# Second FFN: the mean of x taken from row sums, the inverse deviation applied behind the shared expert's and the router's products

## The chip, the cores and the metric

The kernel runs on the 8 cores of one Trainium2 chip. Each core takes one batch element of 128 rows and does the whole computation for it; the cores exchange nothing. The metric is the device time in microseconds of the slowest core. TensorE (PE) multiplies, VectorE (DVE), ScalarE (ACT) and GpSimd (POOL) do the rest, and the SyncE queue (SP) issues the weight transfers.

## What is computed

Four stages on x (128 rows, 256 features), each added to x with a gain tanh(g), each on a layer norm of x: softmax cross attention, a dense-computed mixture of 8 experts (GELU), a sigmoid cross attention, and a mixture of 64 experts with a shared expert (SiLU). The last two, cut:

```python
# third stage: sigmoid attention over the context, on _layernorm(x)
x = jnp.einsum('bdn,bdm->bnm', Q, K) / sqrt(dk)
score = jax.nn.sigmoid(x)
out = jnp.einsum('bvn,bnm->bvm', V, score)
# fourth stage: x is again _layernorm(x); E, I, K = (64, 176, 6)
router_logits = x @ gate_w.T
probs = jax.nn.softmax(router_logits, axis=-1)
topk_w, topk_idx = jax.lax.top_k(probs, K)
topk_w = topk_w / jnp.sum(topk_w, axis=-1, keepdims=True)
h = jax.nn.silu(jnp.einsum('th,eih->tei', x, experts_w1))
y = jnp.einsum('tei,ehi->teh', h, experts_w2)
routed_out = jnp.einsum('teh,te->th', y, combine)
g, u = jnp.split(x @ shared_gate_up.T, 2, axis=-1)
shared_out = jax.nn.silu(g) * u @ shared_down.T
x = x + jnp.tanh(g_ffn[1]) * (routed_out + shared_out)
```

The layer norm is (x - m) / sqrt(v + 1e-5) over the 256 features of a row.

## The kernel before

All experts are computed for all rows, in units of 512 hidden columns: 16 units for the first FFN, 22 for the second, and the shared expert between them (352 hidden columns for the gate and as many for the up half, padded to three chunks of 128 each). Per unit TensorE makes the up products (`up`, float32, L258), ScalarE the activation, and VectorE scales it by the router's weight of each row (`scale`, L589). The down products need two rounded parts of the hidden values (`hid_hi`, rounded by ScalarE at L415, and `hid_lo`, the remainder, by VectorE at L531) and of the weights (`split`, L405 and L521); L293 and L295 multiply them. Up products run two units ahead of down products, over three PSUM banks `ps_up`. The order on every engine is written out by hand, and semaphores join the engines; each engine does its list strictly in order.

Activations of the second FFN are kept with features on the partitions, so both statistics of a row lie along the free dimension there. The stage between the FFNs goes so. VectorE normalizes x into `xn` (L505). TensorE runs five products on zeros (`keep_warm(WARM_NORM2)`, L228) while it waits, then the scores (L370). ScalarE takes two sigmoids (L465). TensorE multiplies the read-out onto x in straight form (`ps_m`, L375), then in turned form (`ps_up[0]`, L379). VectorE takes the statistics of the straight x (`statistics`, L499 and L500), GpSimd the inverse root (`root`, L207), and TensorE spreads both over the partitions by transposing a repeated column (`spread_norm`, L233 and L236). ScalarE copies the turned x out (`keep_turned`, L437), VectorE subtracts the mean (`xc_t`, L512) and multiplies by the inverse deviation (`xt`, L516, one instruction for each half k). Then TensorE does the shared expert's gate half (`up_shared_part(0)`, L270), the router's logits (`gate(1)`, L316), the up half, unit 16, the transposition of the router's weights (L389), unit 17, and the shared down products (`down_shared`, L293 and L295).

On VectorE the router is: largest logit, `neg_max` (`shift1`), after ScalarE's Exp (L474) the choice of six (`choose`, from L558), and the weights `comb1` (L574). Then it multiplies the shared activation with the up half (L654), copies the turned weights (`comb1_t`, L659), and forms `hid_lo`. ScalarE loads another function table at L460, L467 (Exp) and L475 (Silu), and between them rounds weights (`upper_weights`).

Of the kernel before, what the change touches and what calls it, by code (L numbers as in the profile page):

```python
# [9 lines left out]
ALU = mybir.AluOpType  # L10
# [38 lines left out]
WARM_START, WARM_SCORE0, WARM_SOFTMAX0, WARM_NORM1, WARM_NORM2, WARM_NORM3 = 7, 2, 6, 4, 5, 2  # L49
# [29 lines left out]
def flamingo_kernel(nc, pack, b2, w_up, w_down, w_sh_up, w_sh_down, out):  # L79
    with ExitStack() as stack:  # L80
# [19 lines left out]
        xr_t = sb("xr_t", [P, KD, S])  # L100
        xc_t = sb("xc_t", [P, KD, S])
# [48 lines left out]
        def bank(name):  # L150
# [15 lines left out]
            sem(n) for n in ("x_ready", "x_turned", "x_kept", "mean_spread", "rstd_spread"))  # L166
        score0_done, max_ready, probs_ready, probs_turned, probs_t_ready, read0_done = (
# [57 lines left out]
        def _(pe):  # L225
# [4 lines left out]
            def spread_norm(n):  # L230
# [3 lines left out]
                                    ).then_inc(mean_spread, 1)  # L234
                pe.wait_ge(rstd_ready, n + 1)
# [26 lines left out]
            def up_shared_part(part):  # L262
                pe.wait_ge(sh_up_in, 16)
                dst = free_bank(SHARED_PLACE + part)
                for c in range(SH_CHUNKS):
                    for k in range(KD):
                        first = part * SH_PAD + c * P
                        if part == 0 and c == 0:
                            first_use(1, k)
                        m = nc.tensor.matmul(dst[:, c * S:(c + 1) * S], sh_up_sb[:, k, first:first + P],  # L270
                                             xt[:, k, :], start=k == 0, stop=k == KD - 1)
# [41 lines left out]
            def gate(layer):  # L313
                dst = (ps_m[:, 0:E0], ps_o[1][:, D:D + E1])[layer]
                for k in range(KD):
                    m = nc.tensor.matmul(dst, xt[:, k, :], gate_sb[layer][:, k, :], start=k == 0,  # L316
# [26 lines left out]
            spread_norm(1)  # L343
# [20 lines left out]
            for h in range(KD):  # L364
                nc.tensor.matmul(ps_up[0][:, h * S:(h + 1) * S], xs[:, h * P:(h + 1) * P], ident[:], start=h == 0,
                                 stop=False)
            keep_warm(WARM_NORM2)
# [5 lines left out]
            for k in range(KD):  # L373
                pe.wait_ge(score1_ready, k + 1)
                m = nc.tensor.matmul(ps_m[:, 0:D], ctx_tg[:, k, :], score1[:, k, :], start=False, stop=k == KD - 1)  # L375
            m.then_inc(read1_done, 1)
            for k in range(KD):
                for h in range(KD):
                    m = nc.tensor.matmul(ps_up[0][:, h * S:(h + 1) * S], score1[:, k, h * P:(h + 1) * P],  # L379
                                         ctx_tg[:, k, :], start=False, stop=k == h == KD - 1)  # L380
            m.then_inc(x_turned, 1)
            spread_norm(3)

            up_shared_part(0)
            gate(1)
            up_shared_part(1)
            up(FIRST1)
# [12 lines left out]
        def _(act):  # L400
# [27 lines left out]
            def silu(at, task, chunks):  # L428
                act.wait_ge(up_done, task + 1)
                if at >= SHARED_PLACE + 2:  # L430
                    act.wait_ge(scaled, at - SHARED_PLACE - 1)
                nc.scalar.activation(act_sb[:, at % 2, 0:chunks, :].rearrange("p c s -> p (c s)"),  # L432
                                     ps_up[task % 3][:, 0:chunks * S], ACT.Silu).then_inc(act_done, 1)
# [297 lines left out]
```

## Time and profile before

| what | us |
|---|---|
| median of 3 runs | 154.96 (154.34 to 156.59) |
| profiled execution, its own time | 154.38 |
| its span on the slowest core (core 7) | 152.6 |
| spans of the eight cores | 151.3 to 152.6 |
| TensorE busy | 144.3 (95%) |
| VectorE busy | 107.9 (71%) |
| ScalarE busy | 91.2 (60%) |
| GpSimd busy | 4.8 (3%) |

The page follows one execution on the slowest core. Line numbers are those of the kernel before. In a timeline row the first number is the start in microseconds from the span's start, the second how long the instruction took, or a group of like ones from the first start to the last end; what stands in brackets is idle time of the engine just before and what ended it. A float32 product shows as two records of TensorE (`x2`), a transposition as one; products are pipelined, so a record's duration overlaps those of its neighbours. The chain of work that ended last lies on TensorE for 91% of the span.

### The profile page before, as it was taken

The page shows a single profiled execution, that of the slowest core. Times are in us where ns is not written, and L with a number is a line of the kernel's source. Part 1 is how long each engine was busy: PE and PEld are TensorE (multiplying, and loading weights), DVE is VectorE, ACT ScalarE, POOL GpSimd, SP SyncE. Part 2 cuts the span into 40 slices and gives each one's busy share as a digit, 9 for nine tenths or more (in the row PEclk, how much of TensorE's full clock was granted, in tenths as well). Part 3 has the DMA queues.
Part 4 walks back from the last instruction along what each step waited for, and adds up shares of the span by engine and source line. Part 5 has one row for each costly group of instructions (what it writes and reads, how often), then busy time and mean ns, then how long its engine had stood idle before and what let it go on. Part 6 is the DMA issues. An engine that isn't in the chain of part 4 may idle for free.

```text
span 152.6 us, 2911 instructions; the slowest of 8 cores (151.3 to 152.6 us)
## 1 busy us (share of the span) xinstructions
PE 144.3 (95%) x1109; PEld 137.1 (90%) x1109; DVE 107.9 (71%) x185; ACT 91.2 (60%) x165; POOL 4.8 (3%) x14
## 2 busy tenths in 40 slices
PE   7687999999999999989799999999999999999992
PEld 7675999999999999978699999999999999999982
DVE  1146599879787785657459977887678876788752
ACT  3035696666776666573659767765677656776330
POOL 2011300000000000001100000000000000000000
PEclk9999999999999999999999999999999999999999
DMA  4999999999999999999999999999999999400001
GB/s 124 222 300 307 319 339 348 301 352 343 337 324 335 305 293 327 317 348 340 337 336 341 321 334 338 314 300 294 305 351 339 329 336 347 171 0 0 4 0 34
DMA packets 11838, 42.01 MB, mean 275 GB/s; under 512 B 1320, under 2 KB 1712, under 8 KB 11824
## 3 DMA queue, kind: packets, MB, share of 16 engines
q1 hardware_dynamic: 11664, 41.67, 83.6%
q10 hardware_dynamic: 160, 0.16, 0.4%
q8 instruction: 9, 0.15, 0.3%
q14 instruction: 5, 0.04, 0.1%
HBM read 41.69 MB, written 0.13 MB: 274 GB/s over the span
## 4 chain that ended last, share of the span: by engine, by line
PE 91%; DMA 3%; DVE 2%; issue 1%; ACT 0%; POOL 0%; DVEq 0%
PE ps_up L258 45%; PE ps_o L293 13%; PE ps_o L295 7%; PE ps_o L282 6%; PE ps_o L283 5%; PE ps_o L284 5%; DMA packed<-in_pack 3%; PE ps_up L228 2%; PE ps_up L270 2%; PE ps_a L325 1%; PE ps_m L375 1%; PE ps_o L330 1%; PE ps_up L379 1%; PE ps_m L363 0%; PE ps_o L337 0%
## 5 line engine op out<-in xcount | busy, mean ns | idle before, releaser
L258 PE MATMUL ps_up<-xt,up_sb 128*128 128x128 f32 x608 | 73.9, 275 | 0.5 <-DVE xt L516 0.5
L258 PEld LDWEIGHTS ps_up<-xt,up_sb 128*128 128x128 f32 x608 | 71.0, 192 | 1.6 <-issue 0.7
L521 DVE TENSOR_TENSOR split<-down_sb,split 128x1024 fp32r<-128x1024 f32 x38 | 46.3, 1219 | 3.7 <-ACT split L405 3.6
L405 ACT ACTIVATE split<-down_sb 128x1024 fp32r<-128x1024 f32 x38 | 40.0, 1056 | 7.4 <-DMA down_sb<-in_w_down 7.3
L293 PE MATMUL ps_o<-split,hid_hi 128*128 128x512 f32 x84 | 31.9, 414 | 0.0
L531 DVE TENSOR_TENSOR hid_lo<-hid,hid_hi 128x512 fp32r<-128x512 f32 (+1 forms) x39 | 26.7, 684 | 1.5 <-ACT hid_hi L415 0.9
L432 ACT ACTIVATE act_sb<-ps_up 128x512 f32<-128x512 f32 (+1 forms) x23 | 13.6, 593 | 21.0 <-PE ps_up L258 21.0
L589 DVE TENSOR_TENSOR hid<-act_sb,comb_t 128x512 f32<-128x512 f32 x22 | 15.2, 691 | 13.9 <-ACT act_sb L432 13.9
L424 ACT ACTIVATE hid<-ps_up,packed 128x128 f32<-128x128 f32 x64 | 18.3, 373 | 9.6 <-PE ps_up L258 9.6
L295 PE MATMUL ps_o<-split,hid_lo 128*128 128x256 f32 x84 | 23.4, 279 | 0.0
L282 PE MATMUL ps_o<-split,hid_hi 128*128 128x256 f32 x68 | 20.4, 300 | 0.1
L284 PE MATMUL ps_o<-split,hid_lo 128*128 128x256 f32 x68 | 19.2, 282 | 0.0
L283 PE MATMUL ps_o<-split,hid_hi 128*128 128x256 f32 x68 | 19.2, 282 | 0.0
L293 PEld LDWEIGHTS ps_o<-split,hid_hi 128*128 128x128 f32 x84 | 15.8, 189 | 2.8
L295 PEld LDWEIGHTS ps_o<-split,hid_lo 128*128 128x128 f32 x84 | 15.9, 189 | 0.0
L415 ACT ACTIVATE hid_hi<-hid 128x512 fp32r<-128x512 f32 (+1 forms) x23 | 14.2, 616 | 2.6 <-PE ps_o L295 1.5
L282 PEld LDWEIGHTS ps_o<-split,hid_hi 128*128 128x128 f32 x68 | 12.9, 190 | 0.8 <-issue 0.7
L283 PEld LDWEIGHTS ps_o<-split,hid_hi 128*128 128x128 f32 x68 | 12.9, 190 | 0.0
L284 PEld LDWEIGHTS ps_o<-split,hid_lo 128*128 128x128 f32 x68 | 12.9, 189 | 0.0
L539 DVE CAST hid_hi<-hid 128x512 fp32r<-128x512 f32 x16 | 6.8, 424 | 4.5 <-ACT hid L424 1.9
L228 PE MATMUL ps_up<-zeros 128*128 128x128 f32 x48 | 8.7, 346 | 1.1 <-DVE zeros L597 1.1
L228 PEld LDWEIGHTS ps_up<-zeros 128*128 128x128 f32 x48 | 8.3, 259 | 1.1 <-DVE zeros L597 1.1
(115 smaller groups left out, 64.7 us busy)
## 6 DMA issues: line engine op xcount, KB each, us to landing
up_sb<-in_w_up SPq DMA_DIRECT2D x38, 512.0 KB, 19.1
down_sb<-in_w_down SPq DMA_DIRECT2D x38, 512.0 KB, 19.2
sh_up_sb<-in_w_sh_up SPq DMA_DIRECT2D x1, 768.0 KB, 20.0
sh_down_sb<-in_w_sh_down SPq DMA_DIRECT2D x1, 384.0 KB, 19.8
packed<-in_pack SPq DMA_DIRECT2D x1, 256.0 KB, 4.7
packed<-in_pack SPq DMA_DIRECT2D x1, 238.0 KB, 5.1
packed<-in_pack ACTq DMA_DIRECT2D x1, 144.0 KB, 4.9
out_x<-packed SPq DMA_DIRECT2D x1, 128.0 KB, 1.7
```

Of the source, the lines that this page charges most:

```text
L228: nc.tensor.matmul(ps_up[2][:, 0:P], zeros[:], zeros[:], start=True, stop=True)
L258: m = nc.tensor.matmul(dst[:, c * S:(c + 1) * S], up_sb[:, v % UP_SLOTS, k, c * P:(c + 1) * P], xt[:, k, :], start=k == 0, stop=k == KD - 1)
L282: nc.tensor.matmul(dst, hi, weights[:, 0, cols], start=start and c == 0, stop=False)
L283: nc.tensor.matmul(dst, hi, weights[:, 1, cols], start=False, stop=False)
L284: m = nc.tensor.matmul(dst, lo, weights[:, 0, cols], start=False, stop=stop and c == CHUNKS - 1)
L293: nc.tensor.matmul(dst[:].rearrange("p (h d) -> p h d", h=2), hi, weights[:, :, cols], start=start and c == 0, stop=False)
L295: m = nc.tensor.matmul(dst[:, D:2 * D], lo, weights[:, 0, cols], start=False, stop=stop and c == chunks - 1)
L405: nc.scalar.activation(split[:, v % SPLIT_SLOTS, 0, :], down_sb[:, v % DOWN_SLOTS, :], ACT.Copy).then_inc(w_hi, 1)
L424: m = nc.scalar.activation(hid[:, v % 2, c, :], ps_up[v % 3][:, c * S:(c + 1) * S], ACT.Gelu_apprx_tanh, bias=packed[:, col:col + 1])
L521: nc.vector.tensor_tensor(split[:, slot, 1, :], down_sb[:, v % DOWN_SLOTS, :], split[:, slot, 0, :].bitcast(F32), ALU.subtract).then_inc(w ...
L531: nc.vector.tensor_tensor(hid_lo[:, slot, 0:chunks, :], hid[:, at % 2, 0:chunks, :], hid_hi[:, slot, 0:chunks, :].bitcast(F32), ALU.subtra ...
L589: nc.vector.tensor_tensor(hid[:, at % 2], act_sb[:, at % 2], comb1_t[:].unsqueeze(1).broadcast_to([P, CHUNKS, S]), ALU.mult).then_inc(scal ...
```

## The change

The shared expert and the router no longer wait for the normalized x. They multiply `xc_t`, x less its mean, and the inverse deviation is applied behind the products: to the gate half (a new VectorE instruction into `gate_half`), to the shared activation (another, in place, which stands for the up half), and to the logits as `scale` of Exp and in `neg_max`. The expert units still multiply `xt`, the product of `xc_t` and the inverse deviation, now from an SBUF copy `rstd_on_all`.

The mean no longer comes from the statistics of the new x. It is put together in `ps_o[0]` of three terms: the old x's mean, and for each k the row sums of the sigmoids (`accum_out` of L465) times the scaled context, `ctx_tg_mean`. ScalarE copies it to `mean_on_all`, and VectorE subtracts it from the turned x straight from PSUM; the copy of the turned x is gone. The straight form of the read-out comes last of each k. Two of the five products on zeros remain. TensorE's order becomes router, gate half, transposition of the inverse deviation, up half, unit 16. ScalarE rounds unit 17's weights before it saves x.

In the diff below the parts of TensorE, ScalarE and VectorE follow one another. Not shown is that `up_shared_part` and `gate(1)` take `xc_t` in place of `xt`, and that `ctx_tg_mean`, which is `ctx_tg` / 256, is made beside `ctx_tg` in the first FFN.

```diff
-WARM_START, WARM_SCORE0, WARM_SOFTMAX0, WARM_NORM1, WARM_NORM2, WARM_NORM3 = 7, 2, 6, 4, 5, 2
+WARM_START, WARM_SCORE0, WARM_SOFTMAX0, WARM_NORM1, WARM_NORM2 = 7, 2, 6, 4, 2
...
+            pe.wait_ge(var_ready, 3)
+            nc.tensor.matmul(ps_o[0][:, 0:S], mean_var[:, 0:1].broadcast_to([P, P]), ident[:], start=True, stop=False)
             keep_warm(WARM_NORM2)
...
             for k in range(KD):
+                last = k == KD - 1
                 pe.wait_ge(score1_ready, k + 1)
-                m = nc.tensor.matmul(ps_m[:, 0:D], ctx_tg[:, k, :], score1[:, k, :], start=False, stop=k == KD - 1)
-            m.then_inc(read1_done, 1)
-            for k in range(KD):
+                mean = nc.tensor.matmul(ps_o[0][:, 0:S], score_sum[:, k:k + 1].broadcast_to([P, P]),
+                                        ctx_tg_mean[:, k, :], start=False, stop=last)
+                if last:
+                    mean.then_inc(mean_spread, 1)
                 for h in range(KD):
                     m = nc.tensor.matmul(ps_up[0][:, h * S:(h + 1) * S], score1[:, k, h * P:(h + 1) * P],
-                                         ctx_tg[:, k, :], start=False, stop=k == h == KD - 1)
-            m.then_inc(x_turned, 1)
-            spread_norm(3)
-
+                                         ctx_tg[:, k, :], start=False, stop=last and h == KD - 1)
+                if last:
+                    m.then_inc(x_turned, 1)
+                m = nc.tensor.matmul(ps_m[:, 0:D], ctx_tg[:, k, :], score1[:, k, :], start=False, stop=last)
+            m.then_inc(read1_done, 1)
+            pe.wait_ge(x_low_ready, 1)
+            gate(1)
             up_shared_part(0)
-            gate(1)
+            spread_deviation(3)
             up_shared_part(1)
+            pe.wait_ge(xt_ready, 2 * KD)
             up(FIRST1)
...
-                nc.scalar.activation(act_sb[:, at % 2, 0:chunks, :].rearrange("p c s -> p (c s)"),
-                                     ps_up[task % 3][:, 0:chunks * S], ACT.Silu).then_inc(act_done, 1)
+                src = ps_up[task % 3][:, 0:chunks * S]
+                if at == SHARED_PLACE:
+                    act.wait_ge(gate_ready, 1)
+                    src = gate_half[:].rearrange("p c s -> p (c s)")
...
-                nc.scalar.activation(score1[:, k, :], ps_turn[k][:, 0:D], ACT.Sigmoid, scale=float(S) ** -0.5
-                                     ).then_inc(score1_ready, 1)
+                nc.scalar.activation(score1[:, k, :], ps_turn[k][:, 0:D], ACT.Sigmoid, scale=float(S) ** -0.5,
+                                     accum_out=score_sum[:, k:k + 1]).then_inc(score1_ready, 1)
             nc.scalar.preload_act_table(ACT.Exp)
-            keep_turned(3)
+            act.wait_ge(mean_spread, 2)
+            nc.scalar.activation(mean_on_all[:], ps_o[0][:, 0:S], ACT.Copy).then_inc(mean_kept, 1)
+            for u in range(FIRST1 + 1, FIRST1 + LEAD):
+                upper_weights(u)
             act.wait_ge(var_ready, 4)
             nc.scalar.activation(xs, ps_m[:, 0:D], ACT.Copy).then_inc(x_saved, 1)
-            for u in range(FIRST1 + 1, FIRST1 + LEAD):
-                upper_weights(u)
...
-                nc.scalar.activation(pext[1][:, 0:E1], ps_o[1][:, D:D + E1], ACT.Exp, bias=neg_max[:]).then_inc(expo_ready, 1)
+                nc.scalar.activation(pext[1][:, 0:E1], ps_o[1][:, D:D + E1], ACT.Exp, bias=neg_max[:], scale=rstd[:]
+                                 ).then_inc(expo_ready, 1)
...
-                nc.vector.tensor_scalar(neg_max[:], row_max[:], -1.0, None, ALU.mult).then_inc(shifted_ready, 1)
+                dve.wait_ge(rstd_ready, 4)
+                nc.vector.tensor_scalar(neg_max[:], row_max[:], -1.0, rstd[:], ALU.mult, ALU.mult
+                                        ).then_inc(shifted_ready, 1)
...
+            dve.wait_ge(x_turned, 2)
+            dve.wait_ge(mean_kept, 1)
+            nc.vector.tensor_tensor(xc_t[:], ps_up[0][:, 0:D].rearrange("p (k s) -> p k s", k=KD),
+                                    mean_on_all[:].unsqueeze(1).broadcast_to([P, KD, S]), ALU.subtract
+                                    ).then_inc(x_low_ready, 1)
             dve.wait_ge(read1_done, 1)
-            normalize_turned(3, ps_m[:, 0:D])
+            statistics(ps_m[:, 0:D])
             shift1()
+            dve.wait_ge(rstd_spread, 2)
+            link(nc.vector.tensor_copy(rstd_on_all[:], ps_b[:, 0:S]))
+            dve.wait_ge(x_low_ready, 1)
+            for k in range(KD):
+                nc.vector.tensor_tensor(xt[:, k, :], xc_t[:, k, :], rstd_on_all[:], ALU.mult).then_inc(xt_ready, 1)
+            rstd_chunks = rstd_on_all[:].unsqueeze(1).broadcast_to([P, SH_CHUNKS, S])
+            dve.wait_ge(up_done, SHARED_PLACE + 1)
+            nc.vector.tensor_tensor(gate_half[:], ps_up[SHARED_PLACE % 3][:, 0:SH_PAD].rearrange(
+                "p (c s) -> p c s", c=SH_CHUNKS), rstd_chunks, ALU.mult).then_inc(gate_ready, 1)
             route1()
             dve.wait_ge(act_done, SHARED_PLACE + 1)
+            shared_act = act_sb[:, SHARED_PLACE % 2, 0:SH_CHUNKS, :]
+            nc.vector.tensor_tensor(shared_act, shared_act, rstd_chunks, ALU.mult).then_inc(act_scaled, 1)
+            dve.wait_ge(act_scaled, 1)
             dve.wait_ge(up_done, SHARED_PLACE + 2)
```

## Rows read from the trace of the kernel before

**Rows 1.** The page, the span in 40 slices: TensorE busy and granted clock, tenths

```profile
PE   7687999999999999989799999999999999999992
PEclk9999999999999999999999999999999999999999
```

**Rows 2.** The timeline of the boundary: start, duration, engine, line, operation

```profile
69.64 0.41 DVE L505 TENSOR_SCALAR xn<-packed,mean_var,rstd 128x256 f32<-128x256 f32 x1 [0.66 <-POOL rstd L207]
...
70.44 0.60 PE L370 MATMUL ps_a<-packed,xn 128*128 128x256 f32 x2
...
71.50 0.38 ACT L465 ACTIVATE score<-ps_b 128x256 f32<-128x256 f32 x1
...
71.60 1.10 PE L375 MATMUL ps_m<-score,ctx_tg 128*128 128x256 f32 x4
...
71.91 1.28 ACT L467 ACT_TABLE_LOAD   x1
...
72.54 1.05 PE L379 MATMUL ps_up<-ctx_tg,score 128*128 128x128 f32 x8
...
72.74 0.43 DVE L499 BATCH_NORM_STATS2 stats<-ps_m 128x6 f32<-128x256 f32 x1 [0.69 <-PE ps_m L375]
...
73.48 0.55 POOL L207 TENSOR_TENSOR rstd<-mean_var,minus_half 128x1 f32<-128x1 f32 x1 [3.88 <-DVE mean_var L500]
...
73.63 0.38 ACT L437 ACTIVATE xr_t<-ps_up 128x256 f32<-128x256 f32 x1 [0.44 <-PE ps_up L379]
...
74.05 0.42 DVE L512 TENSOR_TENSOR xc_t<-xr_t,ps_a 128x256 f32<-128x256 f32 x1 [0.64 <-ACT xr_t L437]
...
74.51 0.48 DVE L516 TENSOR_TENSOR xt<-xc_t,ps_b 128x128 f32<-128x128 f32 x2
```

**Rows 3.** The timeline from the first shared products to unit 16's down products

```profile
74.95 1.58 PE L270 MATMUL ps_up<-xt,sh_up_sb 128*128 128x128 f32 x12 [0.54 <-DVE xt L516]
...
76.36 0.56 PE L316 MATMUL ps_o<-packed,xt 128*128 128x64 f32 x4
...
77.73 1.28 ACT L475 ACT_TABLE_LOAD   x1
...
77.75 0.23 DVE L558 MAX8 top<-pext 128x8 f32<-128x66 f32 x1 [0.38 <-ACT pext L474]
...
78.15 1.95 PE L258 MATMUL ps_up<-xt,up_sb 128*128 128x128 f32 x16
...
78.89 0.29 DVE L574 TENSOR_SCALAR comb<-chosen,row_inv 128x128 f32<-128x128 f32 x1
...
79.03 0.49 ACT L432 ACTIVATE act_sb<-ps_up 128x384 f32<-128x384 f32 x1
...
79.55 0.56 DVE L654 TENSOR_TENSOR hid<-ps_up,act_sb 128x384 f32<-128x384 f32 x1 [0.38 <-ACT act_sb L432]
...
79.93 0.27 PE L389 MATMUL ps_a<-ident,comb 128*128 128x128 f32 x1
...
80.24 0.29 DVE L659 COPY comb_t<-ps_a 128x128 f32<-128x128 f32 x1
...
80.77 0.56 DVE L531 TENSOR_TENSOR hid_lo<-hid,hid_hi 128x384 fp32r<-128x384 f32 x1 [0.23 <-ACT hid_hi L415]
...
81.25 0.68 DVE L589 TENSOR_TENSOR hid<-act_sb,comb_t 128x512 f32<-128x512 f32 x1
...
81.75 0.47 PE L293 MATMUL ps_o<-sh_split,hid_hi 128*128 128x512 f32 x1
...
82.98 0.68 DVE L531 TENSOR_TENSOR hid_lo<-hid,hid_hi 128x512 fp32r<-128x512 f32 x1
...
84.57 0.47 PE L293 MATMUL ps_o<-split,hid_hi 128*128 128x512 f32 x1
```

**Rows 4.** The timeline of the first softmax: an activation with a sum

```profile
9.69 0.49 ACT L446 ACTIVATE probs<-masked,neg_max,score_scale 128x128 f32<-128x128 f32 x1 [3.17 <-DVE neg_max L615]
...
10.09 0.18 ACT L446 ACTIVATION_READ_ACCUMULATOR probs<-masked,neg_max,score_scale 128x1 f32 x1
```

More of the change, by code:

```diff
@@ L100, in flamingo_kernel @@
         xr_t = sb("xr_t", [P, KD, S])
+        rstd_on_all = sb("rstd_on_all", [P, S])
+        mean_on_all = sb("mean_on_all", [P, S])
+        score_sum = sb("score_sum", [P, KD])
+        ctx_tg_mean = sb("ctx_tg_mean", [P, KD, S])
+        gate_half = sb("gate_half", [P, SH_CHUNKS, S])
         xc_t = sb("xc_t", [P, KD, S])
@@ L166, in flamingo_kernel @@
             sem(n) for n in ("x_ready", "x_turned", "x_kept", "mean_spread", "rstd_spread"))
+        mean_kept, x_low_ready, gate_ready, act_scaled = (
+            sem(n) for n in ("mean_kept", "x_low_ready", "gate_ready", "act_scaled"))
         score0_done, max_ready, probs_ready, probs_turned, probs_t_ready, read0_done = (
@@ L228, in keep_warm, with spread_mean @@
                     nc.tensor.matmul(ps_up[2][:, 0:P], zeros[:], zeros[:], start=True, stop=True)
-            def spread_norm(n):
+            def spread_mean(n):
                 pe.wait_ge(var_ready, n + 1)
@@ L234, in spread_norm, with spread_deviation @@
                                     ).then_inc(mean_spread, 1)
+            def spread_deviation(n):
                 pe.wait_ge(rstd_ready, n + 1)
@@ L267, in up_shared_part @@
                         first = part * SH_PAD + c * P
-                        if part == 0 and c == 0:
-                            first_use(1, k)
                         m = nc.tensor.matmul(dst[:, c * S:(c + 1) * S], sh_up_sb[:, k, first:first + P],
-                                             xt[:, k, :], start=k == 0, stop=k == KD - 1)
+                                             xc_t[:, k, :], start=k == 0, stop=k == KD - 1)
                 m.then_inc(up_done, 1)
@@ L315, in gate @@
                 for k in range(KD):
-                    m = nc.tensor.matmul(dst, xt[:, k, :], gate_sb[layer][:, k, :], start=k == 0,
+                    m = nc.tensor.matmul(dst, (xt, xc_t)[layer][:, k, :], gate_sb[layer][:, k, :], start=k == 0,
                                          stop=k == KD - 1)
@@ L342, in _ @@
             m.then_inc(x_turned, 1)
-            spread_norm(1)
+            spread_mean(1)
+            spread_deviation(1)
             up(0)
@@ L431, in silu @@
                     act.wait_ge(scaled, at - SHARED_PLACE - 1)
-                nc.scalar.activation(act_sb[:, at % 2, 0:chunks, :].rearrange("p c s -> p (c s)"),
-                                     ps_up[task % 3][:, 0:chunks * S], ACT.Silu).then_inc(act_done, 1)
+                src = ps_up[task % 3][:, 0:chunks * S]
+                if at == SHARED_PLACE:
+                    act.wait_ge(gate_ready, 1)
+                    src = gate_half[:].rearrange("p c s -> p (c s)")
+                nc.scalar.activation(act_sb[:, at % 2, 0:chunks, :].rearrange("p c s -> p (c s)"), src, ACT.Silu
+                                     ).then_inc(act_done, 1)
             def keep_turned(n):
@@ L638, in _ @@
                     link(nc.vector.tensor_tensor(xs, ps_a[:, 0:D], xs, ALU.add))
-                    nc.vector.tensor_scalar(ctx_tg[:], ctx_t, tanh_g[:, 1:2], None, ALU.mult
+                    link(nc.vector.tensor_scalar(ctx_tg[:], ctx_t, tanh_g[:, 1:2], None, ALU.mult))
+                    nc.vector.tensor_scalar(ctx_tg_mean[:], ctx_tg[:], 1.0 / D, None, ALU.mult
                                             ).then_inc(ctx_tg_ready, 1)
```

## The prediction

> **What bounds the kernel now.** I read the page first: the slices of the span, to see where TensorE rests and at what clock. It is busy 9 tenths or more in nearly every slice from the fifth to the last but one, with one dip in slices 18 to 20, the boundary between the two FFNs, and the granted clock is 9 tenths or more in every slice [rows 1], so 2.4 GHz throughout. Then the timeline of that boundary, engine by engine [rows 2], to see which step follows which; then the timeline of the first products of the second FFN [rows 3], to see how much lead each of TensorE's inputs has over it. What the reader is to see: in the boundary TensorE waits for the other engines, after 74.95 us it does not any more. So an edit is worth what it moves the start of this unbroken stream forward, less what it adds to the stream, less any new wait in it.
>
> The boundary as it is, in [rows 2]: the second attention's input xn is done at 69.64 + 0.41 = 70.05; the score products start at 70.44; the second sigmoid is at 71.50; the read-out products L375 start at 71.60, the turned ones L379 end at 72.54 + 1.05 = 73.59. Then ScalarE copies the turned x (0.38, to 74.01), VectorE subtracts the mean (0.42, to 74.47) and multiplies by the inverse deviation (two of 0.24 each in a pair of 0.48), and the first product L270 starts at 74.95. From 73.59 to 74.95 are 1.36 us.
>
> The slack behind it, in [rows 3]: the shared down products start at 81.75. They need hid_lo of the shared expert, done at 80.77 + 0.56 = 81.33. A product starts about 0.15 after its last input (xt k=0 done near 74.79, product at 74.95 [rows 2, 3]), so this input could have served a start at 81.48. The slack is only 0.27 us. This number decides the case.
>
> **The change, part by part.** *Warm products.* Five become two, and one product (the mean of the old x) comes in. A full float32 product of 128 columns is two records of 0.117 us (12 records from 74.95 to 76.36 [rows 3]). Net 2 products fewer, 0.47 us: the score products could be issued at 70.44 - 0.47 = 69.97, so now they wait for xn at 70.05 and start at about 70.20. After a restart the first product is some 0.06 longer (L375: three gaps of 0.22 and one last of 0.38 make 1.04, the row has 1.10 [rows 2]), so the gain is 0.17 us.
>
> *Row sums of the sigmoids.* The trace has one activation with a sum, L446 [rows 4]: 0.49 us, and a read of the accumulator of 0.18 that ends 0.09 after it (10.27 against 10.18). For the sigmoid I take 0.02 + 0.09 = 0.11 late; the bounds are 0 (were it hidden) and 0.18 + 0.09 = 0.27 (were nothing overlapped). Read-out then starts at 71.60 - 0.17 + 0.11 = 71.54.
>
> *Mean products and the new order.* Per k now: 2 records of the mean, 4 turned, 2 of 256 columns (0.22 each): 0.70 + 0.44 = 1.14. Block k=0 covers the second sigmoid (done near 71.83). Block k=1 starts at 71.54 + 0.06 + 1.14 = 72.74. The mean's product ends at 72.74 + 0.12 + 0.27 = 73.13, the last turned one at 72.74 + 0.58 + 0.27 = 73.60, against 73.59 before: the four added records cost 0.47, and that the two large ones of k=1 go behind (0.44) pays for them. The straight read-out is done at 74.04 instead of 72.70, which delays the statistics by 1.3 us; nothing in the stream's start needs them any more.
>
> *Mean's copy.* ScalarE loads the exponential's table first: 1.28 us from about 71.86, to 73.14 [rows 2]. The copy takes at most the 0.38 of L437, to 73.56, hidden behind the turned products until 73.60.
>
> *Removed from the path.* The copy of x and the multiplication: 0.38 + 0.03 + 0.28 + 0.04 = 0.73. VectorE subtracts from 73.64 to 74.06, and the router product starts at 74.21. Against 74.95 the stream is **0.74 us** earlier.
>
> *Inside the stream.* Router 0.39 (76.36 to the next part), shared part 0 in 1.41, then the deviation's transposition: 0.11 of TensorE (L389, the same form; it takes about one record of the stream), part 1 in 1.40 (as the 12 records before 78.15), the first expert unit in 1.78 (78.15 to 79.93), transposition 0.11, second unit 1.71. Starts: router 74.21, part 0 74.60, deviation 76.01, part 1 76.12, unit 16 77.52, L389 79.30, unit 17 79.41, shared down products 81.12. Lead before waits: 0.74 - 0.11 = **0.63 us**.
>
> *The inverse deviation.* Statistics and GpSimd's root took 72.74 to 73.48 + 0.55 = 74.03 [rows 2]; the same 1.29 from 74.08 ends at 75.37, ahead of the transposition's place at 76.01: hidden. GpSimd does nothing else there. Waiting behind it on VectorE is only the logit shift. From the logits (76.36 + 0.56) to Silu's table load at 77.73 were 0.81 [rows 3]; all of that after 75.37, and 0.1 for the new per-row scale of Exp (a quarter of the 0.38 of L437, an estimate), ends at 76.28, the load at 77.56, before the gate half that Silu needs. The rounding of unit 17's weights, which ScalarE now does ahead of the copy of x, is at most four of L437's 0.38, 1.52 (1024 columns against 256), from 73.56 to 75.08: hidden too. What it holds up, the saved x, is wanted only at the end.
>
> *VectorE's new chain.* Transposition done at 76.01 + 0.27 = 76.28. Copy of it 0.29 (L659): 76.32 to 76.61. Two multiplications, 0.48: to 77.12; unit 16 could start at 77.27 and wants 77.52, so 0.25 us of cover is left. Gate half 0.56 (L654's size, also from PSUM), starting 0.08 inside its predecessor (81.25 against 81.33): 77.04 to 77.60. Silu 0.49 fits beside the routing. Routing, 77.75 to 78.89 + 0.29 = 1.43 before [rows 3]: 77.52 to 78.95; its transposition wants it at 79.30, cover 0.3. The added scaling of the activation 0.56: 78.87 to 79.43. The hidden product 0.56: 79.47 to 80.03. From its end to hid_lo's start was 80.77 - 80.11 = 0.66, with ScalarE's rounding between: 80.69, done at 81.25. Two operations of 0.56 and a copy of 0.29 are added, and the chain still ends 0.08 before the old one.
>
> *Where they meet.* hid_lo at 81.25 allows a start at 81.40; TensorE is there at 81.12. It waits 0.28 us and is left with 81.75 - 81.40 = **0.35 us**. The next down products need hid_lo at 82.98 + 0.68 = 83.66 (now 83.58), and start at 84.57 (now 84.22): 0.6 us of cover, so no second wait. Later units lie as before. The SP queue isn't moved; its issues follow TensorE and VectorE by tenths.
>
> The profiled execution took 154.38 us (span 152.6 and 1.8 around it); less 0.35 is 154.0. The median of the runs is 154.96, 0.6 above the profiled one; less 0.35 it is 154.6, which I give.
>
> A rule that speaks against the change: the Trainium skill, "ScalarE: Activation LUTs", section "What ACT_TABLE_LOAD costs", has about 1.28 us for a load and 1.38 more of drain, 2.66 per switch. The row first: load at 77.73 for 1.28, next activation at 79.03, 0.02 after it [rows 3]. By the row the mean's copy starts at 73.14, by the rule at 74.5.
>
> **The rivals.** *The lead is kept whole.* If VectorE's chain is 0.28 shorter than summed, no wait arises: 0.63 us, 154.3. For it: operations that overlap more than 0.08. Against: each step has a semaphore between. Two in ten.
>
> *The chain ends later and the kernel is slower.* The place is the shared down products. The point is 0.35 us more than my sum (hid_lo after 81.60). The accumulator's read at its upper bound gives 0.16, the three overlaps of 0.08 not had 0.24, a mean copy that ends after the turned products some 0.1: together 0.5, so 154.96 + 0.15 = 155.1; twice that miss is 155.6. For it: six dependent steps. Against: all but the scaling in place have a row of their own size. Two in ten.
>
> *The table load drains.* Were 1.38 us added behind a load, the mean's copy would start at 74.52, the subtraction 1.2 us later than forecast, and the kernel take 154.6 + 1.2 = 155.8. The rows at 77.73 and 79.03 exclude nearly all of it: one in a hundred. That is what the skill's rule above would give.
>
> *The clock falls.* With three fewer warm products and a new wait, TensorE rests about 0.3 us ahead of the scores. Were the granted clock 1.2 GHz for one unit of some 3.2 us (81.75 to 84.57 is 2.8 [rows 3]), that unit would take up to 3 us longer: 157.6. Against: the old boundary had gaps too, and the clock stayed [rows 1]. Three in a hundred.
>
> **How the numbers follow.** The forecast has 0.56, the kept lead 0.20, the late chain 0.20, the drain 0.01, the clock 0.03. The gains run from 0.63 to -0.6 without the clock; the accumulator and overlaps move the sum 0.4 either way, and the medians of three runs lie in 154.3 to 156.6. That gives 153.8 to 155.6. About 2% (3.1 us) is what a measurement of this kernel can tell from no change. Only the clock reaches that: slower 0.03, faster 0.01 (no sum gives 3 us), within 0.96.
>
> **What would show it.** Right: the router product about 0.7 us after the last turned product's end, near 74.2; the deviation's transposition without a wait; no gap ahead of unit 16; a gap of 0.2 to 0.4 ahead of the shared down products, released by VectorE's hid_lo; the accumulator's reads 0.18 each. Wrong: a gap ahead of unit 16 or of the routing's transposition (then the multiplication or the gate half is late), the mean's copy ending after the turned products, or granted clock under 1.00 between 67 and 85 us.

## The result and the profile after

The changed kernel takes 153.54 us (median, 153.26 to 155.67), the kernel before in the same comparison 154.42 us. The ratio is 0.9963, with a 95% interval from 0.9947 to 0.9978: 0.57 us less, between 0.34 and 0.82. The forecast was 0.35 less and, with 0.96, a change of under 2%; the measured 0.37% is one. The forecast time of 154.6 us stood on the first three runs of the kernel before (154.96 us); the ratio makes 154.39 us of these. The median of 153.54 us itself lies 0.26 under the forecast range (153.8 to 155.6), because the kernel before came out 0.54 lower in this comparison too. Runs in which some cores had a lower granted clock and took much longer (171.9 to 173.4 us at 0.85, for the kernel before with two products on zeros) are left out of every ratio. The profiled execution's span is 151.7 us against 152.6. Spans and granted clocks of three of its cores, core 4 the one profiled:

```profile
core 3: 151.6 us, clock 0.998
core 4: 151.7 us, clock 1.000
core 5: 150.5 us, clock 1.000
```

The clock stayed at 2.4 GHz. The timeline of the boundary in the changed kernel, start and duration in us, with the changed kernel's line numbers (L372 is the first straight product, which puts x into `ps_m`, L529 is xn, L382 are the scores, L487 the sigmoids, L388 the mean's products, L393 the turned read-out, L489 the table load, L491 the mean's copy, L679 the subtraction, L324 the router, L278 the shared up products):

```profile
67.93 0.70 PE L372 MATMUL ps_m<-packed,ident 128*128 128x256 f32 x2 [0.65 <-DVE packed L605]
...
69.23 0.41 DVE L529 TENSOR_SCALAR xn<-packed,mean_var,rstd 128x256 f32<-128x256 f32 x1 [0.66 <-POOL rstd L214]
...
69.70 0.70 PE L382 MATMUL ps_a<-packed,xn 128*128 128x256 f32 x2
...
70.43 0.38 ACT L487 ACTIVATE score<-ps_a 128x256 f32<-128x256 f32 x1 [2.78 <-PE ps_a L382]
...
70.71 0.19 ACT L487 ACTIVATION_READ_ACCUMULATOR score<-ps_a 128x1 f32 x1
...
71.05 0.46 PE L388 MATMUL ps_o<-ctx_tg_mean,score_sum 128*128 128x128 f32 x2 [0.22 <-ACT score L487]
...
71.36 1.28 ACT L489 ACT_TABLE_LOAD   x1
...
72.45 0.61 PE L393 MATMUL ps_up<-ctx_tg,score 128*128 128x128 f32 x4
72.65 0.28 ACT L491 ACTIVATE mean_on_all<-ps_o 128x128 f32<-128x128 f32 x1
...
73.10 0.42 DVE L679 TENSOR_TENSOR xc_t<-ps_up,mean_on_all 128x256 f32<-128x256 f32 x1 [1.45 <-PE ps_up L393]
...
73.58 0.66 PE L324 MATMUL ps_o<-packed,xc_t 128*128 128x64 f32 x4
...
74.07 1.56 PE L278 MATMUL ps_up<-xc_t,sh_up_sb 128*128 128x128 f32 x12
```

And two rows of the kernel before that [rows 2] don't have, the first straight product (L363) and the first sigmoid:

```profile
68.34 0.70 PE L363 MATMUL ps_m<-packed,ident 128*128 128x256 f32 x2 [0.65 <-DVE packed L579]
...
71.07 0.38 ACT L465 ACTIVATE score<-ps_a 128x256 f32<-128x256 f32 x1 [3.39 <-PE ps_a L370]
```

The first straight product of x stands at 67.93 here and at 68.34 in the kernel before. From it the first sigmoid is 2.50 us away (2.73 before), the read-out 3.12 (3.26 in [rows 2]), the stream's first product 5.65 (6.61 in [rows 3]). The copy of x and the multiplication are gone between 73.06, the end of the turned products, and 73.58. The next fence is the same timeline up to unit 16's down products (L246 the inverse deviation's transposition, L686 its copy, L689 `xt`, L692 the gate half, L697 the added scaling, L700 the hidden product, L555 `hid_lo`, L301 down products):

```profile
75.46 0.27 PE L246 MATMUL ps_b<-ident,rstd 128*128 128x128 f32 x1
...
75.57 1.50 PE L278 MATMUL ps_up<-xc_t,sh_up_sb 128*128 128x128 f32 x12
...
75.77 0.29 DVE L686 COPY rstd_on_all<-ps_b 128x128 f32<-128x128 f32 x1 [0.63 <-PE ps_b L246]
76.10 0.49 DVE L689 TENSOR_TENSOR xt<-xc_t,rstd_on_all 128x128 f32<-128x128 f32 x2
76.51 0.55 DVE L692 TENSOR_TENSOR gate_half<-ps_up,rstd_on_all 128x384 f32<-128x384 f32 x1
...
76.91 1.95 PE L268 MATMUL ps_up<-xt,up_sb 128*128 128x128 f32 x16
...
78.11 0.29 DVE L600 TENSOR_SCALAR comb<-chosen,row_inv 128x128 f32<-128x128 f32 x1
78.31 0.55 DVE L697 TENSOR_TENSOR act_sb<-act_sb,rstd_on_all 128x384 f32<-128x384 f32 x1
...
78.70 0.27 PE L407 MATMUL ps_a<-ident,comb 128*128 128x128 f32 x1
...
78.89 0.56 DVE L700 TENSOR_TENSOR hid<-ps_up,act_sb 128x384 f32<-128x384 f32 x1
...
79.49 0.52 ACT L433 ACTIVATE hid_hi<-hid 128x384 fp32r<-128x384 f32 x1 [1.81 <-DVE hid L700]
...
80.11 0.56 DVE L555 TENSOR_TENSOR hid_lo<-hid,hid_hi 128x384 fp32r<-128x384 f32 x1 [0.46 <-ACT hid_hi L433]
...
80.82 0.47 PE L301 MATMUL ps_o<-sh_split,hid_hi 128*128 128x512 f32 x1
...
82.33 0.69 DVE L555 TENSOR_TENSOR hid_lo<-hid,hid_hi 128x512 fp32r<-128x512 f32 x1
...
83.64 0.48 PE L301 MATMUL ps_o<-split,hid_hi 128*128 128x512 f32 x1
```

TensorE has no gap ahead of unit 16 (76.91) nor ahead of the routing's transposition (78.70). The one new wait is ahead of the shared down products: unit 17's sixteen records begin at 78.81 and took 1.71 before (from L389 to the shared down products 1.82 in [rows 3], less 0.11 for L389), so they are through at 80.52; `hid_lo` ends at 80.11 + 0.56 = 80.67, and the products start at 80.82: a wait of 0.30. The profile marks no idle time there, because a record's duration overlaps the next; the runs below test it. So 0.96 us of lead at the stream's start, 0.82 at the transposition (78.70 - 67.93 = 10.77 against 11.59), and 0.52 us behind the wait (12.89 against 13.41). From there to the end nothing changes, as E below shows.

The two distances that I use from here on, both from the first straight product of x: **S** to the first shared down product, and **E** to the start of the last down product of all. S and E are 13.41 and 81.22 us before, 12.89 and 80.71 after. E ends at these rows, of the kernel before (core 7) and of the changed one (core 4):

```profile
149.56 0.28 PE L284 MATMUL ps_o<-split,hid_lo 128*128 128x256 f32 x1
```

```profile
148.65 0.28 PE L292 MATMUL ps_o<-split,hid_lo 128*128 128x256 f32 x1
```

All eight cores have them within 0.06 us, though the point they start from lies between 66.77 and 68.34 us in these two executions.

### The profile page after: what moved, and what is told of

Read it like the earlier page. It is cut to its first block, busy times and chain, and to the rows that moved or that the text cites. A ratio compares the mean times of both kernels' runs of the same rounds, so it can differ in the third digit from the quotient of the medians.

```text
span 151.7 us, 2917 instructions; the slowest of 8 cores (150.5 to 151.7 us)
## 1 busy us (share of the span) xinstructions
PE 143.5 (95%) x1108; PEld 135.3 (89%) x1108; DVE 109.3 (72%) x189; ACT 90.9 (60%) x167; POOL 4.8 (3%) x14
## 4 chain that ended last, share of the span: by engine, by line
PE 82%; DMA 10%; DVE 2%; SPq 2%; ACT 1%; issue 1%; DVEq 0%
PE ps_up L268 40%; PE ps_o L301 13%; DMA down_sb<-in_w_down 10%; PE ps_o L303 7%; PE ps_o L290 6%; PE ps_o L291 5%; PE ps_o L292 5%; PE ps_up L278 2%; SPq L192 1%; DVE split L545 1%; ACT split L423 1%; SPq L196 1%; PE ps_up L393 1%; DVE hid_lo L555 0%; PE ps_m L372 0%
## 5 line engine op out<-in xcount | busy, mean ns | idle before, releaser
L301 PE MATMUL ps_o<-split,hid_hi 128*128 128x512 f32 x84 | 31.9, 414 | 0.0
L555 DVE TENSOR_TENSOR hid_lo<-hid,hid_hi 128x512 fp32r<-128x512 f32 (+1 forms) x39 | 26.7, 685 | 1.7 <-ACT hid_hi L433 1.2
L454 ACT ACTIVATE act_sb<-ps_up 128x512 f32<-128x512 f32 x22 | 13.1, 597 | 20.7 <-PE ps_up L268 20.7
L301 PEld LDWEIGHTS ps_o<-split,hid_hi 128*128 128x128 f32 x84 | 15.8, 189 | 2.8
L235 PE MATMUL ps_up<-zeros 128*128 128x128 f32 x42 | 7.0, 323 | 1.1 <-DVE zeros L623 1.1
L235 PEld LDWEIGHTS ps_up<-zeros 128*128 128x128 f32 x42 | 6.5, 237 | 1.1 <-DVE zeros L623 1.1
```

The lines of the kernel that those rows point to most:

```text
L301: nc.tensor.matmul(dst[:].rearrange("p (h d) -> p h d", h=2), hi, weights[:, :, cols], start=start and c == 0, stop=False)
L555: nc.vector.tensor_tensor(hid_lo[:, slot, 0:chunks, :], hid[:, at % 2, 0:chunks, :], hid_hi[:, slot, 0:chunks, :].bitcast(F32), ALU.subtra ...
```

## The experiments

The products on zeros are called warm products here. "Scaling" is the multiplication of the shared activation by the inverse deviation, in place. Kernels with the scaling left out or doubled, with the extra operation or without the row sums give another output; they serve to measure.

| kernel | S | E | E less the changed kernel's | ratio of time to the kernel before |
|---|---|---|---|---|
| before | 13.41 | 81.22 | +0.51 | 1 |
| changed | 12.89 | 80.71 | 0 | 0.9963 (0.9947 to 0.9978) |
| before, two warm products | 13.18 | 80.98 | +0.27 | 1.0009 (0.9981 to 1.0037) |
| before, one more operation | 13.73 | 81.53 | +0.82 | |
| before, shared down later | | 81.25 | +0.54 | |
| changed, no scaling in place | 12.59 | 80.39 | -0.32 | |
| changed, scaling twice | 13.48 | 81.29 | +0.58 | 1.0037 (0.9984 to 1.0089) |
| changed, shared down later | | 80.40 | -0.31 | 0.9945 (0.9924 to 0.9966) |
| changed, scaling on GpSimd | 13.22 | 81.05 | +0.34 | 0.9964 (0.9939 to 0.9989) |
| changed, no warm products | 12.88 | 80.70 | -0.01 | 0.9979 (0.9949 to 1.0008) |
| changed, straight read-out first | 13.32 | 81.13 | +0.42 | |
| changed, no row sums | 12.79 | 80.61 | -0.10 | |

S and E are medians over the cores, good to 0.01 us (over cores 0 to 3 for the last two, since cores 4 to 7 had a granted clock of 0.84 over the span there). Where the shared down products come later, S is no longer the same distance and is left out. The ratios can't tell 0.3 us, which is 0.2% of the time; S and E tell 0.05 us: in each row they agree within 0.02 and 0.08 us over the cores. The marks ahead of an edit repeat too: the router starts at 5.64 or 5.65 in every version of the changed kernel in this table whose edit lies behind it. Therefore the verdicts below go by S and E.

**Is the wait on hid_lo real?** Its chain one operation shorter:

```diff
-            nc.vector.tensor_tensor(shared_act, shared_act, rstd_chunks, ALU.mult).then_inc(act_scaled, 1)
-            dve.wait_ge(act_scaled, 1)
```

> The changed kernel without the in-place scaling of the shared activation (left out: the up half of the shared expert keeps an unscaled product, so the output differs). Measure: from the first straight product of x at the boundary to the first shared down product, 13.41 us before the change and 12.89 after it. My theory, that TensorE waits for hid_lo there by 0.30 us: VectorE's chain gets about 0.5 us shorter, the wait goes, and the stage takes 12.89 - 0.30 = 12.59 us; the time falls by 0.3 us and no more. Rival, that TensorE has no wait on this chain and the rest of the gain is lost elsewhere: stage stays at 12.89.

S is 12.59, as expected of the wait. The timeline of core 0:

```profile
80.83 0.56 DVE L555 TENSOR_TENSOR hid_lo<-hid,hid_hi 128x384 fp32r<-128x384 f32 x1 [0.21 <-ACT hid_hi L433]
...
81.83 0.47 PE L301 MATMUL ps_o<-sh_split,hid_hi 128*128 128x512 f32 x1
```

`hid_lo` ends at 81.39, 0.44 us ahead of the product, which follows its predecessors without rest. The chain got 0.60 shorter, 0.30 of which is seen.

And one operation longer:

```diff
             dve.wait_ge(act_scaled, 1)
+            nc.vector.tensor_tensor(shared_act, shared_act, rstd_chunks, ALU.mult).then_inc(act_scaled, 1)
+            dve.wait_ge(act_scaled, 2)
```

> The changed kernel with the in-place scaling of the shared activation done twice (the output differs by that factor). My theory: the chain already decides, so all of one dependent 384-column operation, 0.56 + 0.03, is seen: stage 12.89 + 0.59 = 13.48 us, time +0.6 against the changed kernel, about equal to the kernel before. Rival, that there is still cover: less than 0.3 us is seen.

S is 13.48: all 0.59 is seen. The timeline of core 0 names the releaser:

```profile
81.04 0.56 DVE L555 TENSOR_TENSOR hid_lo<-hid,hid_hi 128x384 fp32r<-128x384 f32 x1 [0.46 <-ACT hid_hi L433]
...
81.75 0.47 PE L301 MATMUL ps_o<-sh_split,hid_hi 128*128 128x512 f32 x1 [0.65 <-DVE hid_lo L555]
```

**How much cover had the old chain?** In the kernel before:

```diff
+            shared_act = act_sb[:, SHARED_PLACE % 2, 0:SH_CHUNKS, :]
+            link(nc.vector.tensor_tensor(shared_act, shared_act, xt[:, 0, :].unsqueeze(1).broadcast_to([P, SH_CHUNKS, S]),
+                                         ALU.mult))
             dve.wait_ge(up_done, SHARED_PLACE + 2)
```

> The kernel before with one added 384-column multiplication, in place on the shared activation, ahead of its product with the up half (the output differs). My theory, that the old chain had 0.27 us of cover ahead of the shared down products: of the 0.59 us added about 0.3 are seen, stage 13.41 + 0.3 = 13.7 us. Rival, no cover: 14.0. Rival, much cover: 13.41.

S is 13.73, 0.32 more, of 0.59 added. So the cover was 0.27 us, the number that the prediction took from [rows 3]. On core 0:

```profile
81.38 0.56 DVE L531 TENSOR_TENSOR hid_lo<-hid,hid_hi 128x384 fp32r<-128x384 f32 x1 [0.46 <-ACT hid_hi L415]
...
82.09 0.47 PE L293 MATMUL ps_o<-sh_split,hid_hi 128*128 128x512 f32 x1
```

From the end of `hid_lo` (81.94) to the product are 0.15 us, as in the changed kernel.

**How much of the gain is the count of warm products?** The kernel before with that constant alone:

```diff
-WARM_START, WARM_SCORE0, WARM_SOFTMAX0, WARM_NORM1, WARM_NORM2, WARM_NORM3 = 7, 2, 6, 4, 5, 2
+WARM_START, WARM_SCORE0, WARM_SOFTMAX0, WARM_NORM1, WARM_NORM2, WARM_NORM3 = 7, 2, 6, 4, 2, 2
```

> The kernel before with two products on zeros ahead of the scores instead of five, nothing else. My theory: the scores start when xn is there, 0.35 us earlier or less (the changed kernel had them 0.33 earlier and the sigmoid 0.23 earlier), so the stage is 0.2 to 0.3 us shorter, about 13.15 us, at a granted clock of 1.00. So up to a half of the measured gain of the change is this one constant. Rival, that the products on zeros hold the clock: the granted clock in the boundary falls below 1.00 and the kernel is slower by some us.

The scores start 1.77 us after the first straight product instead of 2.10, the sigmoid 2.50 instead of 2.73, and S and E fall by 0.23 and 0.24. The granted clock is 1.00 in the boundary. Of the 0.51 us of the change about 0.24 are this constant, for the first sigmoid is at 2.50 in the changed kernel too; the mean out of row sums, the new order and the late scaling together give 0.27. The time itself showed nothing (ratio 1.0009, 0.9981 to 1.0037); the interval holds the 0.9984 that 0.24 us make.

None at all, in the changed kernel:

```diff
-WARM_START, WARM_SCORE0, WARM_SOFTMAX0, WARM_NORM1, WARM_NORM2 = 7, 2, 6, 4, 2
+WARM_START, WARM_SCORE0, WARM_SOFTMAX0, WARM_NORM1, WARM_NORM2 = 7, 2, 6, 4, 0
```

> The changed kernel with no products on zeros ahead of the scores. They end before xn is there, so nothing is gained or lost: stage 12.89 us. Rival, the clock: with the longer rest of TensorE the granted clock falls below 1.00 after the boundary and the time rises by up to 3 us.

S is 12.88, E 80.70, and the granted clock 1.00 on all eight cores from 66 to 82 us. Neither gain nor loss: the remaining two are through when xn is (four records at 0.117 us each from 69.14 give 69.61, and xn is done at 69.64), and the clock does not hang on them. The rival of the clock falls for this boundary.

**What does the row sum cost?**

```diff
-                nc.scalar.activation(..., ACT.Sigmoid, scale=float(S) ** -0.5,
-                                     accum_out=score_sum[:, k:k + 1]).then_inc(score1_ready, 1)
+                nc.scalar.activation(..., ACT.Sigmoid, scale=float(S) ** -0.5
+                                     ).then_inc(score1_ready, 1)
```

> The changed kernel without the row sums of the sigmoids (the mean's products multiply another column, so the mean is wrong). My theory: the accumulator's read delays the read-out products by 0.09 us (0.62 against 0.53 us from the first sigmoid's start to the first product), so the stage is 0.1 us shorter: 12.8. Rival, that the read is hidden: 12.89; that both reads stand in the path: 12.5.

The mean's products multiply another column here, which the diff above leaves out, so the mean is wrong; their number and size stay. The read-out starts 3.03 us after the first straight product instead of 3.12, S and E are 0.10 less. One read of the accumulator is in the path, less what it overlaps; the second hides behind the products of k=0.

**What is the new order within k worth?** The straight products first again, as in the kernel before:

```diff
                 pe.wait_ge(score1_ready, k + 1)
+                m = nc.tensor.matmul(ps_m[:, 0:D], ctx_tg[:, k, :], score1[:, k, :], start=False, stop=last)
+                if last:
+                    m.then_inc(read1_done, 1)
                 mean = nc.tensor.matmul(...)
...
-                m = nc.tensor.matmul(ps_m[:, 0:D], ctx_tg[:, k, :], score1[:, k, :], start=False, stop=last)
-            m.then_inc(read1_done, 1)
```

> The changed kernel with the straight read-out products first in each k again, ahead of the mean's and the turned ones. My theory: the turned x is ready two records of 256 columns later (0.44 us); the router product starts 0.44 us later, 6.09 us after the first straight product of x against 5.65; the down stage sees it all, since the chain shifts with it: 13.33 us, nearly all of the change's gain gone. Rival: ScalarE's copy of the mean or the table load sets the start, and less than 0.2 is seen.

The router starts 6.08 us after the first straight product, 0.43 later, and S and E follow by 0.43 and 0.42. Without this order the change would have left 0.09 of its 0.51 us. The statistics come earlier here and S and E are later by the router's whole delay, so the statistics are off the path.

**Can the wait be filled?** The order of TensorE alone is changed, in both kernels:

```diff
             up(FIRST1 + 1)
+            up(FIRST1 + 2)
             down_shared()
-            for v in range(FIRST1 + 2, UNITS):
+            down1(FIRST1)
+            for v in range(FIRST1 + 3, UNITS):
```

> The changed kernel with unit 18's up products ahead of the shared down products; all work is kept. My theory: TensorE fills its 0.30 us wait with work, so the time falls by 0.3 us below the changed kernel: 0.9945 of the kernel before. In place of the stage I read the start of unit 16's down products after the first straight product of x: 16.23 before, 15.71 after the change, 15.41 here. Rival, that unit 16's down products then wait for their own hid_lo (15.09 + 0.15 after the change): no wait by 0.15 us, if this margin is less the gain is partial.

> The kernel before with unit 18's up products ahead of the shared down products. My theory: no wait was there, so nothing is gained: unit 16's down products start 16.23 us after the first straight product of x, as before. Rival, that the order itself is worth something: 15.9.

In the changed kernel E falls by 0.31, to 80.40, the value without the scaling (80.39): the wait is filled whole. The intermediate mark that I had named, the start of unit 16's down products, moved by 0.22 only (15.49 against 15.71, 15.41 expected), and in the kernel before it moved 0.11 the wrong way (16.34 against 16.23) while E stayed (81.25 against 81.22). So in this order the mark comes about 0.1 later in both kernels; why was not tested, and E is the one to go by. TensorE's rows in the changed kernel with this order, core 0:

```profile
79.17 3.74 PE L268 MATMUL ps_up<-xt,up_sb 128*128 128x128 f32 x32
82.66 0.47 PE L301 MATMUL ps_o<-sh_split,hid_hi 128*128 128x512 f32 x1
...
83.78 0.40 PE L301 MATMUL ps_o<-split,hid_hi 128*128 128x512 f32 x1
```

Units 17 and 18 follow one another for 3.49 us, 79.17 to 82.66, without a gap. The ratio is 0.9945 (0.9924 to 0.9966), the lowest of the kernels on that chip; it fits E (0.82 us under the kernel before, 0.9947), but its interval overlaps that of the change.

**Can GpSimd do the scaling?**

```diff
             root(3)
+            pool.wait_ge(gate_ready, 1)
+            pool.wait_ge(act_done, SHARED_PLACE + 1)
+            pool.tensor_tensor(shared_act, shared_act, rstd_on_all[:].unsqueeze(1).broadcast_to([P, SH_CHUNKS, S]),
+                               ALU.mult).then_inc(act_scaled, 1)
...
-            nc.vector.tensor_tensor(shared_act, shared_act, rstd_chunks, ALU.mult).then_inc(act_scaled, 1)
```

> The changed kernel with the in-place scaling of the shared activation on GpSimd, which is idle there; all work is kept. Silu ends 0.7 us before VectorE is through with the routing. If GpSimd needs no more than about 0.7 us for 384 columns, the chain is 0.5 shorter and the stage 12.59. Rival: GpSimd takes over 1.3 us for it (its power of one column takes 0.55), and the stage is as long as or longer than 12.89.

S is 13.22, 0.33 more than with VectorE. GpSimd took 1.00 us for 384 columns, more than the 0.7 that a gain asked for, and ended 10.89 us after the first straight product; VectorE's own scaling ends at 10.93 in the changed kernel. So there was nothing to gain. The loss is another matter, and the timeline of core 0 shows who paid:

```profile
77.97 1.00 POOL L233 TENSOR_TENSOR act_sb<-act_sb,rstd_on_all 128x384 f32<-128x384 f32 x1 [3.00 <-ACT act_sb L459]
77.99 1.06 DVE L596 TENSOR_TENSOR chosen<-pext,prep 128x64 f32<-128x64 f32 x1
...
79.08 0.29 DVE L605 TENSOR_SCALAR comb<-chosen,row_inv 128x128 f32<-128x128 f32 x1
79.28 0.55 DVE L704 TENSOR_TENSOR hid<-ps_up,act_sb 128x384 f32<-128x384 f32 x1
```

VectorE's `chosen`, two inputs of 64 columns from SBUF, takes 1.06 us instead of 0.22: it starts 0.02 behind GpSimd's operation and ends 0.08 behind it, and on all eight cores it takes 1.05 or 1.06. The routing's weights are late by 0.83, and TensorE waits for their transposition (11.34 us after the first straight product against 10.77). That late transposition sets S: `hid_lo` ends at 81.05 here, 0.25 ahead of the shared down products. That is what the Trainium skill, "GPSIMD Engine Reference", section "Specifications", warns of: GpSimd's SBUF interfaces are shared with VectorE, with contention for VectorE instructions with two SBUF inputs. The trace agrees.

**A version without the scaling in the chain, and all work kept.** The up half's inverse deviation goes to the rows of the shared expert's output:

```diff
-                multiply_down(SHARED_PLACE, SH_CHUNKS, sh_split[:], ps_o[0], True, False)
+                multiply_down(SHARED_PLACE, SH_CHUNKS, sh_split[:], ps_b, True, True)
...
+                if v in (FIRST1 + 5, FIRST1 + 7):
+                    half = (v - FIRST1 - 5) // 2
+                    if half == 0:
+                        link(nc.vector.tensor_tensor(row_gain[:], rstd[:], tanh_g[:, 3:4], ALU.mult))
+                        dve.wait_ge(down_done, SHARED_PLACE + 1)
+                        dve.wait_ge(x_saved, 1)
+                    link(nc.vector.scalar_tensor_tensor(xs, ps_b[:, half * D:(half + 1) * D], row_gain[:], xs,
+                                                        ALU.mult, ALU.add))
```

> The changed kernel without the in-place scaling of the shared activation; the up half's inverse deviation is applied to the rows of the shared expert's output instead, from a PSUM bank of its own, in two operations of 0.48 us some units later, where VectorE rests 0.7 us per unit. All work is kept. My theory, that the dependent 0.59 us in the chain causes the wait and VectorE's load later doesn't matter: the stage to the first shared down product is 12.59 us against 12.89 of the changed kernel and 13.41 of the kernel before, and the time 0.9943 of the kernel before. Rival: the two late operations push unit 21's or 23's hid_lo behind TensorE and take back up to 0.3 us, so the distance from the shared down products to the end grows.

> The changed kernel as it is, in the same call, so that the one above has it to compare with. By the stage, 0.52 us less than the kernel before: 0.9966 of its time; the stage is again 12.89 us. Rival: part of the 0.37% of the first comparison was chance, and the ratio is nearer 0.999.

These two ran at a lower granted clock on all eight cores (0.93 to 0.95 over the span; the kernel before took 161.56 us there), so no time of theirs stands beside the others. Two cores of the first had the full clock in the boundary. Core 2, columns: window, PE, PEld, DVE, ACT and POOL busy, PEclk, DMA share, GB/s:

```profile
20.00:66.00 46.00, 46.00 (x361) 45.42 (x360) 34.21 (x58) 27.59 (x67) 0.00 (x0) 0.88 1.00 326
66.00:82.00 16.00, 15.05 (x117) 13.77 (x116) 9.59 (x28) 10.35 (x19) 1.10 (x2) 1.00 1.02 334
82.00:100.00 18.00, 18.00 (x124) 17.16 (x123) 14.13 (x19) 12.62 (x19) 0.00 (x0) 0.85 0.99 305
```

On these two S is 12.59 and 12.58, as expected. The changed kernel's core 0 in the same stretch, and late in the span:

```profile
66.00:82.00 16.00, 15.22 (x104) 13.86 (x104) 7.68 (x18) 9.10 (x17) 1.10 (x2) 0.84 1.01 336
...
120.00:150.00 30.00, 30.00 (x230) 28.42 (x229) 23.20 (x29) 18.07 (x27) 0.00 (x0) 1.00 0.38 129
```

Its S is 13.52 at a clock of 0.84 there, and `hid_lo` ends 0.14 ahead of the product, so the wait is there at the lower clock too; the 12.89 that was expected of it needs the full clock and can't be read. On cores 4 to 7 both kernels had the same granted clock (0.95 from 72.5 to 86 us on core 4), and there S is 12.89 to 12.93 with the rows scaled and 13.06 to 13.11 in the changed kernel. Against the kernel before the ratios are 0.9965 (0.9936 to 0.9994) for the row-scaled one and 0.9940 (0.9891 to 0.9989) for the change, intervals that overlap. Whether the row scaling wins time stays open; that it takes the wait away is shown, and E could not be read, since the clock changed in each core at another time.

## Why the prediction was right, and where its sizes were off

The mechanism is the forecast one: the stream starts earlier, the added VectorE work catches TensorE at the shared down products, and the rest of the lead is lost there. The size was 0.35 us against 0.51 to 0.52 in the trace and 0.57 in time.

- *Warm products and the scores.* 0.17 us was predicted for the first sigmoid; it is 0.23. The step that was mis-sized is the start "about 0.15 after its last input": the scores start 0.06 us after xn (69.70 against 69.23 + 0.41), 0.33 earlier than before. The first score product takes 0.10 longer behind this rest (0.70 against 0.60), where 0.06 was taken.
- *Row sums.* 0.11 predicted, 0.10 by the run without them. The accumulator's reads take 0.19 and 0.20 (70.71 and 71.14), 0.18 predicted.
- *Mean products and the order.* The turned products' end was to be 2.06 us after the read-out's start (71.54 to 73.60); it is 73.06 - 71.05 = 2.01. The order is worth 0.43, predicted 0.44.
- *The mean's copy hidden.* It starts at 72.65, where the table load ends (71.36 + 1.28 = 72.64), and ends 0.13 ahead of the turned products. The rival of a load that drains gives 1.38 us more there and falls: 0.01 us lies between them, and 0.02 between the end of ScalarE's last read (71.14 + 0.20) and the load. The Trainium skill's 2.66 us per switch ("ScalarE: Activation LUTs", "What ACT_TABLE_LOAD costs") differs from what these traces show, 1.28 and 0.02 at most behind the two loads at 71.36 here and at 77.73 in [rows 3], and the measurement decides.
- *The stream's start.* 0.74 predicted, 0.96 measured. Of the 0.22, 0.06 is the scores, 0.01 to 0.02 the sums, 0.05 the products, and 0.09 again the start after a wait: the router begins 0.06 after the subtraction (73.58 against 73.52), where 0.15 was taken. From the turned products' end to the router are 0.52; the signs at the prediction's end say "about 0.7", its own sum 0.61 (73.60 to 74.21).
- *Inside the stream.* 0.11 was to be added, 0.14 is lost (0.96 to 0.82). The router takes 0.49 and not 0.39, since it is now the product behind a rest; the transposition takes its 0.11 (75.46 to 75.57), and the up half with 1.34 gives 0.06 back.
- *VectorE's chain.* 5.24 us from the transposition's start to `hid_lo`'s end predicted, 5.21 measured (75.46 to 80.67). `xt` is done at 76.59, 0.32 ahead of unit 16 (0.40 by the prediction's times, 77.12 to 77.52), and the routing's weights 0.30 ahead of their transposition (78.40 to 78.70; 0.35 predicted). The covers are a little smaller than forecast, and neither place has a gap.
- *The meeting.* A wait of 0.28 predicted, 0.30 measured. The gain is larger than forecast because the chain itself began earlier (the transposition 7.53 us after the first straight product, 7.67 predicted), not because the wait was smaller: 0.35 and this 0.14 and the 0.03 of the chain make the 0.52. Unit 16's `hid_lo` ends at 83.02, its product starts at 83.64: 0.6 us of cover, as predicted.

The rivals: the lead kept whole is refuted by the run without scaling, in which S falls by the 0.30 that the wait takes; the late chain by S, which fell by more than forecast; the drain by the rows above; the clock by the 1.00 of the changed kernel and of the run without warm products.

What this didn't settle: the measured 0.57 has 0.06 us more than E. That is well inside its interval, and lies ahead of the boundary or in chance. The first straight product stood at 67.64 in the mean of the cores before and 67.44 after, and the same mean is 67.6 to 68.7 in the other profiled executions with all cores at full clock, though their edits lie behind this point. Ahead of it ScalarE waits for weights by different amounts each time. Waits from 14 to 66 us, total, times, longest, of the kernel before (core 7), then of the changed one (core 4):

```profile
ACT split L405 <- DMA down_sb<-in_w_down: 7.3, 11, 1.5
```

```profile
ACT split L423 <- DMA down_sb<-in_w_down: 14.9, 14, 2.2
```

## What to carry to other kernels

When work is moved behind the products to start them sooner, it does not vanish: it joins the chain of the first consumer that needs it, so compute the cover of that consumer first. Here a lead of 0.82 us ended as 0.52, because VectorE's lengthened chain to one consumer had 0.27 us of cover before and none after. If a new wait of TensorE is short, an independent product ahead of it in the order may pay more surely than a shorter chain. For effects far under 1% compare distances between marks within the trace, behind the part whose timing DMA scatters.

## What the runs showed of the hardware beyond that

A product starts 0.06 us after VectorE's result in two places (scores behind xn, router behind `xc_t`) and 0.15 in another (`hid_lo` to the shared down products, 80.67 to 80.82). What decides between the two is not settled here. A VectorE operation with two SBUF inputs ended only 0.08 us behind a two-input one of GpSimd that had started just ahead of it, and took 1.06 us for 0.22. Exp of 64 columns took 0.40 us with a scale per row (at 75.18 in the changed kernel) against 0.31 without (at 77.40 before).
